# Matmuls with unread results in the attention and in the cycles without a front: an audio tower on one Trainium2 core

## The chip, the cores and the metric

The kernel runs on one core of one Trainium2 chip. The metric is the device time of one execution in microseconds (us). Six units matter here: TensorE (PE for its matmuls, PEld for its weight loads), VectorE (DVE), ScalarE (ACT), GpSimd (POOL), SyncE (SP, which issues the plain DMAs), and the DMA engines. TensorE's clock is granted at one of two levels, 1.2 and 2.4 GHz; the profile tells the granted clock of a stretch as a share of 2.4 GHz.

## What is computed

The input is 32 batches of 100 channels by 512 tokens, in float32. Each batch goes through:

```python
h = layer_norm(conv1d(x, embed_w))                     # 100 -> 128 channels, 7 taps
for layer in range(8):                                 # the tower
    y = layer_norm(depthwise_conv(h, 7 taps))
    h = h + gamma * (gelu(y @ W1.T + b1) @ W2.T + b2)  # 128 -> 384 -> 128
h = layer_norm(h)
h = h + linear_attention(layernorm(h))                 # 8 heads, elu + 1
h = h + experts(layernorm(h))
```

`experts` scores every token against two lists of 128 keys per head (8 heads), takes the best 8 of the 64 sums of each head, and so has 64 of 16384 experts per token. Each expert is a row of 128 "down" weights and a row of 128 "up" weights: `out = sum_k softmax_k * gelu(token . down_k) * up_k`.

## The kernel before

**Units of work.** A tile is 128 tokens; a batch has 4 tiles. Four batches are a group, and there are 8 groups (`QUADS`): group 0 runs by the plan `HEAD`, groups 1 to 6 are one hardware loop over the plan `BODY` (`Fori`), group 7 runs by `TAIL`. The queues of all engines are written out in the same order, cycle by cycle.

**Cycle and slot.** A slot is one head of one tile: 8 experts for each of 128 tokens. POOL fetches them with 8 indirect DMAs (`gather`, L486), one per expert, each of which brings a row of "down" and "up" for 128 tokens into the buffer `ring`, which has 7 slots (`RING`). A cycle is two slots, so a tile takes 4 cycles. `HEAD` and `BODY` have 56 cycles (14 tiles), `TAIL` 64 (16 tiles): 456 cycles, 912 slots, 7296 gathers.

**What follows a gather.** VectorE forms the 8 dot products of a slot (`dots`, L1378). ScalarE applies gelu to a pair of slots (L938), VectorE multiplies by the softmax weights (`val`, L1392). VectorE adds up half of the "up" rows (`apply`, L1399 and L1401). ScalarE scales the other half in place (`scale_rows`, L947), and TensorE adds these up in PSUM (`sum_rows`, L679, 512 columns into `bank_u`). POOL may fetch into a slot of the ring again when `row_summed` and `applied` of the slot's last use have come, and when the list of experts is there (`chosen`): a gather of slot s waits for the row sum of slot s - 7.

**The front.** While the experts of one batch run, the tower and the attention of the next are made, one of 12 stages per cycle (`plan.front` maps a cycle to batch and stage): embedding, 8 layers, final norm (`LN_ATTN_AT` adds the norm of the attention), attention (`ATTN_AT`, stage 10), last norm (stage 11). In the body the batches give 3, 4, 3 and 4 tiles to the gathers (`sizes=(3, 4, 3, 4)`), so they take 12, 16, 12 and 16 cycles, and a front of 12 stages leaves no cycle free in the one case and 4 in the other. In the body the attention falls on cycles 6, 22, 34 and 50, and the cycles without a front are 8 to 11 and 36 to 39. The head has the attention at 10, 22, 34 and 50 and cycles 36 to 39 without a front. The tail has the attention at 10, 26 and 42, and no front in cycles 0 to 3, 12 to 15, 28 to 31 and 44 to 63. The tower and the attention of the very first batch are made ahead of the cycles, in the prologue, by direct calls of `centre`, `hide`, `qkv`, `kv` and so on.

**Two tiles per group without gathers.** The last tiles of two batches of each group are computed densely, against all experts, in 64 bursts in the next group: `cross` (L700, tokens against "down"), gelu on ScalarE, a mask on VectorE (`gate_burst`, L1325), `gather_up` (L708, gate against "up"), and `add_burst` on VectorE (L1335). The mask is made by `scatter` (L718) in "sets". `plan.first` and `plan.second` say which cycles begin a burst or a set in their middle and at their end; `second_done` finishes, early in cycle c + 1, the burst that `second_begun` started at the end of cycle c.

**Order on TensorE.** `cycle` (from L770 on) writes it out by hand. In a cycle without a front: `second_done` of the cycle before (a `gather_up`, which waits for the masked gate), the row sum of slot 2c - 2, a transpose of the tokens in one cycle of four (`turn`), `dense_begun`, the row sum of slot 2c - 1, `dense_done`, `second_begun`, and the scores for the next cycle. In an attention cycle: the row sum of slot 2c - 2, `qkv`, `second_done`, `kv` (L617, waits for VectorE's elu), `dense_begun`, the row sum of slot 2c - 1, `mix` (L625 and L628), `spread_den` (L633), `attn_out` (L640), `dense_done`, `second_begun`, scores. In the cycle behind an attention (stage 11) both row sums stand first. TensorE works its queue in this order, so a wait holds up all that stands behind it.

PSUM has 8 banks: `bank_a`, `bank_b` and two `bank_c` for the front, two `bank_s` for scores and tokens, `bank_u` for the row sums, `bank_d` for the dense tiles.

Of the kernel before, what the change touches and what calls it, by code (L numbers as in the profile page):

```python
# [15 lines left out]
DIM, INTER, LAYERS = 128, 384, 8  # L16
# [16 lines left out]
LNS = LAYERS + 4  # L33
# [4 lines left out]
STAGES = LAYERS + 4  # L38
# [7 lines left out]
QUAD = 4  # L46
# [117 lines left out]
def build(nc, t, out):  # L164
    with ExitStack() as ctx:
# [335 lines left out]
        def _(pe):  # L501
            mm = nc.tensor.matmul

            def make_embedding():

                pe.wait_ge(first_loaded, 16 * len(FIRST_LOADS))
                pe.wait_ge(masks, 5)
                pe.wait_ge(consts, 1)
                for k in range(TAPS):
                    dst = (bank_a if k < 4 else bank_b)[0:CIN, (k % 4) * DIM:(k % 4 + 1) * DIM]  # L510
                    mm(dst, emb_s[:, :, k], center[:, :], start=True, stop=True)
                mm(bank_u[:, 0:LNS], center[:, :], cb_s, start=True, stop=True).then_inc(emb_made, 1)
                pe.wait_ge(emb_copied, 1)
# [28 lines left out]
            def centre(m, k):  # L542

                if k == 0:
                    pe.wait_ge(x_loaded, at(11, (m + 1) * 16))
                elif k == 1 or k == LN_ATTN:
                    pe.wait_ge(affine, at(12, m * 2 + (1 if k == 1 else 2)))
                elif k == LN_PEER:
                    pe.wait_ge(h2_done, at(13, m + 1))
                for i, p in enumerate(PARTS):  # L550
                    if 2 <= k <= LN_FINAL:
                        pe.wait_ge(added, at(14, m * 2 * LAYERS + (2 * (k - 2) + i + 1)))
                    dst = centred_bank[i][:, 0:SEQ // 2]
                    if k <= LAYERS:
                        src = xin if k == 0 else h
                        for tap in range(TAPS):
                            w = emb_w[:, tap, :] if k == 0 else dw[:, (k - 1) * TAPS + tap, :]
                            last = mm(dst, w, src[:, tap + p.start:tap + p.stop], start=(tap == 0),  # L558
                                      stop=(tap == TAPS - 1))
                    else:  # L560
                        src = {LN_FINAL: hin, LN_ATTN: hf, LN_PEER: h2}[k]
                        last = mm(dst, center[:, :], src[:, p], start=True, stop=True)
                    last.then_inc(centred, 1)
# [73 lines left out]
            def attn_out(m):  # L637

                pe.wait_ge(mix_done, at(22, m + 1))
                mm(bank_c[0][:, :], wo[:, :], mixed[:, :], start=True, stop=True).then_inc(out_made, 1)  # L640
# [123 lines left out]
            def second_done(q, plan, c):  # L764
                if c in plan.second:
                    kind, i = plan.second[c]
                    if kind == "burst":
                        gather_up(q, i)

            def cycle(q, plan, c):  # L770
                b, st = plan.front.get(c, (None, None))
                m = q * QUAD + b if b is not None else None
                k = LN_AT.get(st)

                begun = c > 0 or plan.burst
                late = st in (ATTN_AT, ATTN_AT + 1)
                if late:
                    sum_rows(q, 2 * c - 2)
                if late and st == ATTN_AT + 1:
                    sum_rows(q, 2 * c - 1)  # L780
                if st == ATTN_AT:
                    qkv(m)
                if k is not None:
                    centre(m, k)
                second_done(q, plan, c - 1)
                if begun and not late:
                    sum_rows(q, 2 * c - 2)
                if c % CHUNKS == TURN_AT and c in plan.lists:
                    _, i, _, _, place = plan.lists[c]
                    turn(q, i, place + CHUNKS + 1)  # L790
                if k is not None:
                    variance(m, k)
                if st == ATTN_AT:
                    kv(m)
                dense_begun(q, plan, c)
                if k is not None:
                    spread_std(m, k)
                if begun and not (late and st == ATTN_AT + 1):
                    sum_rows(q, 2 * c - 1)
                if st in MLP_AT:  # L800
                    hide(m, MLP_AT[st])
                if st == LN_ATTN_AT:
                    centre(m, LN_ATTN)
                    variance(m, LN_ATTN)
                    spread_std(m, LN_ATTN)
                if st == ATTN_AT:
                    mix(m)
                    spread_den(m)
                    attn_out(m)
                dense_done(q, plan, c)  # L810
                if st in MLP_AT:
                    project(m, MLP_AT[st])
                second_begun(q, plan, c)
                next_scores(q, plan, c + 1)

# [800 lines left out]
```

## Time and profile before

| | |
|---|---|
| median of 3 runs | 9628.91 us (9626.67 to 9630.45) |
| the profiled execution | 9625.17 us |
| its span, first to last instruction | 9623.4 us |
| mean granted TensorE clock | 0.874 |
| busy: PE / DVE / ACT / POOL | 7877.8 / 7246.3 / 5584.5 / 7146.5 us |
| matmul instructions | 31102 (a float32 matmul runs as two) |
| gathers | 7296 |
| DMA | 1339 MB, 139 GB/s |

The profile is one execution. It gives the start, duration and idle time before every instruction, and what ended that idle time ("<-DVE gate L1325": the multiplication at line 1325 on VectorE). "issue" is idle time that no semaphore in the profile ended. Ends of matmuls are modelled. All times in the rows are counted from the first instruction.

### The profile page before, as it was taken

The numbers are of one execution on the slowest core, as the hardware profiler recorded it, in microseconds if no ns is written. First come the engines' busy times: TensorE is split into PE (matmuls) and PEld (weight loads), VectorE is DVE, ScalarE is ACT, GpSimd is POOL, SyncE is SP. The second block draws the span as 40 slices with busy tenths as digits, with TensorE's granted clock in tenths as the row PEclk, the third lists the DMA queues.
The fourth block names the chain that finished last, engine by engine and source line by source line (L and its number), as shares of the span: only waits on it lengthen the run. The fifth ranks groups of instructions, "written<-read, shape, count | busy, mean of one in ns | idle before, by whom it ended". The sixth has DMA issues, their size and how long they took to land.

```text
span 9623.4 us, 144101 instructions
## 1 busy us (share of the span) xinstructions
PE 7877.8 (82%) x31102; PEld 5648.4 (59%) x31102; DVE 7246.3 (75%) x38149; ACT 5584.5 (58%) x10056; POOL 7146.5 (74%) x7318
## 2 busy tenths in 40 slices
PE   8788787888878788887888878888887888778752
PEld 6556565666656566565666656566565666456530
DVE  3677877778787777888778787777877778777664
ACT  3555565666656566565666656566565666556542
POOL 0777777777777777777777777777777777777777
PEclk8889898899988899898899988899898999789875
DMA  0334445445554545555455555545555455454443
GB/s 29 106 106 131 131 138 149 148 142 151 148 148 149 142 147 150 148 152 149 147 148 147 150 148 148 151 142 149 147 147 153 147 144 149 143 144 134 138 129 101
DMA packets 983195, 1339.45 MB, mean 139 GB/s; under 512 B 599121, under 2 KB 730578, under 8 KB 967570
## 3 DMA queue, kind: packets, MB, share of 16 engines
q0 software_dynamic: 350208, 956.77, 34.4%
q1 hardware_dynamic: 632082, 373.03, 13.6%
q8 instruction: 273, 4.47, 0.2%
q14 instruction: 632, 5.18, 0.2%
HBM read 1203.41 MB, written 126.62 MB: 138 GB/s over the span
## 4 chain that ended last, share of the span: by engine, by line
PE 32%; POOL 30%; DVE 17%; issue 14%; ACT 5%; DMA 1%; DVEq 0%; POOLq 0%; SPq 0%; ACTq 0%
POOL ring L486 30%; PE bank_a L558 5%; PE bank_c L558 4%; DVE ring L1378 3%; PE bank_u L679 3%; PE bank_d L700 3%; PE bank_s L645 2%; PE bank_c L590 2%; PE bank_d L718 2%; PE bank_b L570 2%; PE bank_a L599 2%; DVE half_u L1215 2%; PE bank_b L599 1%; DVE half L1210 1%; PE bank_d L708 1%
## 5 line engine op out<-in xcount | busy, mean ns | idle before, releaser
L486 POOL DMA_INDIRECT ring<-in_experts,expert x7296 | 7144.0, 979 | 2462.9 <-issue 2389.8
L1378 DVE CUSTOM_DVE_ANT_0 ring<-ring,tok 128x128 f32<-128x128 f32 x7296 | 1614.0, 285 | 470.5 <-DMA ring<-in_experts,expert 452.6
L679 PE MATMUL bank_u<-ring,ident 128*128 128x512 f32 x1824 | 1086.0, 685 | 188.5 <-ACT ring L947 137.3
L947 ACT ACTIVATE ring<-ring,val 128x128 f32<-128x128 f32 x3648 | 1147.5, 390 | 57.8 <-DVE val L1392 51.4
L1401 DVE SCALAR_TENSOR_TENSOR acc<-ring,val,acc 128x128 f32<-128x128 f32 x3192 | 901.7, 343 | 12.6 <-DVE val L1392 0.4
L700 PE MATMUL bank_d<-dense_q,down 128*128 128x256 f32 x1792 | 607.2, 470 | 356.1 <-DVE dense_acc L1335 271.8
L938 ACT ACTIVATE gelu<-dot 128x16 f32<-128x16 f32 x456 | 98.3, 216 | 1373.7 <-DVE dot L1378 1372.7
L558 PE MATMUL bank_a<-h,dw 128*128 128x256 f32 x3584 | 858.0, 391 | 5.2 <-issue 5.2
L558 PE MATMUL bank_c<-h,dw 128*128 128x256 f32 x3584 | 815.9, 378 | 0.0
L708 PE MATMUL bank_d<-gate,up 128*128 128x256 f32 x1792 | 559.3, 441 | 299.8 <-DVE gate L1325 299.5
L558 PEld LDWEIGHTS bank_a<-h,dw 128*128 128x128 f32 x3584 | 668.9, 192 | 154.3 <-issue 66.5
L558 PEld LDWEIGHTS bank_c<-h,dw 128*128 128x128 f32 x3584 | 677.7, 189 | 96.6
L970 ACT ACTIVATE staged<-bank_d 128x512 f32<-128x512 f32 x448 | 467.9, 1044 | 442.6 <-PE bank_d L718 435.0
L718 PE MATMUL bank_d<-hot_a,hot_b 128*128 128x256 f32 x1792 | 552.0, 436 | 167.6 <-DVE hot_b L1311 112.1
L700 PEld LDWEIGHTS bank_d<-dense_q,down 128*128 128x128 f32 x1792 | 372.8, 225 | 525.1 <-DVE dense_acc L1335 263.7
L962 ACT ACTIVATE gate<-bank_d 128x512 f32<-128x512 f32 x448 | 267.6, 597 | 704.2 <-PE bank_d L700 702.2
L570 PEld LDWEIGHTS bank_b<-mean_w,square 128*128 128x128 f32 x3072 | 411.7, 202 | 409.1 <-ACT square L885 334.8
L708 PEld LDWEIGHTS bank_d<-gate,up 128*128 128x128 f32 x1792 | 370.8, 216 | 450.1 <-DVE gate L1325 383.1
L570 PE MATMUL bank_b<-mean_w,square 128*128 128x1 f32 x3072 | 407.1, 253 | 250.9 <-ACT square L885 250.6
L645 PE MATMUL bank_s<-score_w,qc 128*128 128x512 f32 x912 | 573.0, 716 | 30.1 <-ACT tok L953 23.1
L936 ACT ACT_TABLE_LOAD x456 | 585.0, 1283 | 8.1
L1378 DVE DVE_READ_ACCUMULATOR2_ANT dot<- 128x1 f32 x7296 | 582.5, 80 | 0.0
(200 smaller groups left out, 15366.2 us busy)
## 6 DMA issues: line engine op xcount, KB each, us to landing
ring<-in_experts,expert POOLq DMA_INDIRECT x7296
masks_d<-staged SPq DMA_DIRECT2D x112, 1024.0 KB
mask<-masks_d SPq DMA_DIRECT2D x224, 512.0 KB
down<-in_down_t SPq DMA_DIRECT2D x448, 128.0 KB
up<-in_up_b SPq DMA_DIRECT2D x448, 128.0 KB
out<-outt SPq DMA_DIRECT2D x114, 64.0 KB
xin<-in_x SPq DMA_DIRECT2D x32, 200.0 KB
w<-in_w SPq DMA_DIRECT2D x2, 1536.0 KB
```

Source lines behind the costliest of these rows:

```text
L486: pool.indirect_dma_start(ring[:, slot % RING, k, :], None, t["experts"], bass.IndirectOffsetOnAxis(ap=expert[:, g % 2, col:col + 1], axis=0),
L558: last = mm(dst, w, src[:, tap + p.start:tap + p.stop], start=(tap == 0), stop=(tap == TAPS - 1))
L570: last = mm(bank_b[:, i:i + 1], square[:, i * P:(i + 1) * P], mean_w[:, 0:1], start=True, stop=True)
L645: mm(bank_s[place % 2][:, :], src[:, of * P:(of + 1) * P], score_w[:, c * CHUNK:(c + 1) * CHUNK], start=True, stop=False)
L679: mm(bank_u[:, :].rearrange("p (k d) -> p k d", d=DIM), ident[:, :], ring[:, slot % RING, ON_DVE:TOPK, DIM:2 * DIM], start=(head == 0), st ...
L700: last = mm(bank_d[:, a * GROUP:(a + 1) * GROUP], down[:, i % 2, a, :], dense_q[:, :], start=True, stop=True)
L708: last = mm(bank_d[:, 0:GROUP], up[:, i % 2, a, :], gate[:, a, :], start=(a == 0), stop=(a == 1))
L718: last = mm(bank_d[:, i * 2 * NKEY:(i + 1) * 2 * NKEY].rearrange("p (t a) -> p t a", t=2), hot_b[:, j % 2, i, :], hot_a[:, j % 2, 2 * i:2 ...
L936: nc.scalar.preload_act_table(ACT.Gelu_apprx_tanh)
L947: last = activate(up_row, up_row, ACT.Copy, scale=val[:, pair % 2, col:col + 1])
L1378: last = v.tensor_tensor_reduce(ring[:, r, k, 0:DIM], ring[:, r, k, 0:DIM], tok[:, g % 2, 0:DIM], 1.0, 0.0, ALU.mult, ALU.add, d[:, col:co ...
L1401: last = v.scalar_tensor_tensor(out=acc[:, k, :], in0=row, scalar=a, in1=acc[:, k, :], op0=ALU.mult, op1=ALU.add)
```

## The change

`keep_busy(spare, times)` issues matmuls of the identity with the first layer's 128 x 384 `w1` into a bank of PSUM from which nobody reads the result: `bank_b` in the attention (six ahead of `kv`, two between `spread_den` and `attn_out`), `bank_a` in the cycles without a front, `idle` (two ahead of `second_done` where the cycle before has an entry in `plan.second`, three ahead of `dense_begun`, one ahead of `dense_done`, one ahead of `second_begun`). The tail's cycles 0 to 3 are not counted as idle. In the first idle cycle behind a front TensorE also waits, ahead of all this, for the `normed` of that front's last norm.

```diff
@@ -501,6 +501,11 @@
             mm = nc.tensor.matmul
 
+            def keep_busy(spare, times):
+
+                for _ in range(times):
+                    mm(spare[:, 0:INTER], ident[:, :], w1[:, 0, :], start=True, stop=True)
+
@@ -773,6 +778,7 @@
                 k = LN_AT.get(st)
 
                 begun = c > 0 or plan.burst
+                idle = st is None and not (plan.last and c < AHEAD)
                 late = st in (ATTN_AT, ATTN_AT + 1)
@@ -782,6 +788,10 @@
                     qkv(m)
                 if k is not None:
                     centre(m, k)
+                if idle and plan.front.get(c - 1, (0, 0))[1] == STAGES - 1:
+                    pe.wait_ge(normed, at(17, (q * QUAD + plan.front[c - 1][0]) * 2 * LNS + 2 * LNS))
+                if idle and c - 1 in plan.second:
+                    keep_busy(bank_a, 2)
                 second_done(q, plan, c - 1)
                 if begun and not late:
                     sum_rows(q, 2 * c - 2)
@@ -791,7 +801,10 @@
                 if k is not None:
                     variance(m, k)
                 if st == ATTN_AT:
+                    keep_busy(bank_b, 6)
                     kv(m)
+                if idle:
+                    keep_busy(bank_a, 3)
                 dense_begun(q, plan, c)
@@ -806,10 +819,15 @@
                 if st == ATTN_AT:
                     mix(m)
                     spread_den(m)
+                    keep_busy(bank_b, 2)
                     attn_out(m)
+                if idle:
+                    keep_busy(bank_a, 1)
                 dense_done(q, plan, c)
                 if st in MLP_AT:
                     project(m, MLP_AT[st])
+                if idle:
+                    keep_busy(bank_a, 1)
                 second_begun(q, plan, c)
                 next_scores(q, plan, c + 1)
```

## Rows read from the trace of the kernel before

**Rows 1.** The page: busy time of the engines (part 1), and the chain's shares (part 4).
```profile
PE 7877.8 (82%) x31102; PEld 5648.4 (59%) x31102; DVE 7246.3 (75%) x38149; ACT 5584.5 (58%) x10056; POOL 7146.5 (74%) x7318
...
PE 32%; POOL 30%; DVE 17%; issue 14%; ACT 5%; DMA 1%; DVEq 0%; POOLq 0%; SPq 0%; ACTq 0%
```

**Rows 2.** Line 486: ns min/median/max, first and last start; idle before (us, times).
```profile
L486 POOL DMA_INDIRECT ring<-in_experts,expert x7296: 942/949/1469, 223.9 to 9609.4; - x198
...
  issue: 2389.8, 7115
  PE bank_u L679: 51.8, 111
```

**Rows 3.** POOL's waits (us, times, longest), cycles 36 to 39, groups 1, 2, 3, 5, 6.
```profile
POOL ring L486 <- PE bank_u L679: 6.9, 5, 4.6
...
POOL ring L486 <- PE bank_u L679: 8.2, 4, 5.3
...
POOL ring L486 <- PE bank_u L679: 0.6, 2, 0.3
...
POOL ring L486 <- PE bank_u L679: 6.8, 4, 5.3
...
POOL ring L486 <- PE bank_u L679: 0.9, 3, 0.3
```

**Rows 4.** Timeline of POOL, group 1: start us, us, what [idle before].
```profile
2143.54 1.25 POOL L486 DMA_INDIRECT ring<-in_experts,expert  x1 [4.60 <-PE bank_u L679]
```

**Rows 5.** Timeline of PE, group 1, start of cycle 35.
```profile
2141.58 1.98 PE L679 MATMUL bank_u<-ring,ident 128*128 128x512 f32 x4
```

**Rows 6.** Windows: cycle 22 of groups 1, 2, 3, 6; PE, PEld, DVE, ACT, POOL, PEclk.
```profile
1841.30:1874.70 33.40, 23.16 (x61) 14.17 (x61) 20.95 (x93) 10.82 (x19) 25.78 (x26) 0.65 0.38 109
3000.10:3035.30 35.20, 24.89 (x61) 14.96 (x61) 20.95 (x94) 10.87 (x19) 26.97 (x28) 0.60 0.37 109
4159.10:4189.70 30.60, 21.08 (x61) 13.01 (x61) 20.85 (x94) 10.01 (x19) 23.58 (x24) 0.72 0.37 108
...
7625.60:7657.50 31.90, 21.37 (x62) 12.93 (x61) 20.88 (x93) 10.90 (x19) 24.59 (x25) 0.72 0.36 107
```

**Rows 7.** Timeline of PE, group 1, cycle 22 and the start of 23.
```profile
1847.39 1.03 PE L609 MATMUL bank_a<-wkv,xhat 128*128 128x256 f32 x4
1852.51 2.08 PE L708 MATMUL bank_d<-gate,up 128*128 128x256 f32 x4 [4.09 <-DVE gate L1325]
1855.42 2.09 PE L617 MATMUL bank_b<-kvt,act 128*128 128x129 f32 x8 [0.83 <-DVE act L1169]
1858.77 2.07 PE L718 MATMUL bank_d<-hot_a,hot_b 128*128 128x256 f32 x4 [1.26 <-DVE dense_acc L1335]
...
1877.99 1.98 PE L679 MATMUL bank_u<-ring,ident 128*128 128x512 f32 x4
```

**Rows 8.** Windows of group 1 by granted clock: inside cycle 22, inside cycle 34.
```profile
1851.10:1875.00 23.90, 17.21 (x42) 10.83 (x42) 16.85 (x75) 4.93 (x10) 18.41 (x19) 0.50 0.39 112
...
2117.40:2127.50 10.10, 7.88 (x20) 5.29 (x20) 7.76 (x43) 3.64 (x8) 7.72 (x8) 0.50 0.72 180
2127.60:2131.00 3.40, 2.27 (x13) 1.44 (x14) 1.50 (x4) 1.60 (x3) 2.54 (x3) 1.00 0.33 96
```

**Rows 9.** Timeline of PE, group 6, start of cycle 36.
```profile
7939.94 1.58 PE L708 MATMUL bank_d<-gate,up 128*128 128x256 f32 x4 [2.72 <-DVE gate L1325]
7941.31 1.92 PE L679 MATMUL bank_u<-ring,ident 128*128 128x512 f32 x2
```

**Rows 10.** Windows: cycles 36 to 39 of group 1.
```profile
2158.70:2222.50 63.80, 39.55 (x88) 20.05 (x88) 59.25 (x322) 29.13 (x55) 47.89 (x49) 0.74 0.52 150
```

**Rows 11.** Timeline of PE, the last matmuls of the kernel.
```profile
9615.74 3.78 PE L679 MATMUL bank_u<-ring,ident 128*128 128x512 f32 x4 [16.26 <-ACT ring L947]
```

**Rows 12.** The core's span and mean granted clock.
```profile
core 0: 9623.4 us, clock 0.874
```

**Rows 13.** Timeline of POOL, group 6, cycle 38.
```profile
7945.22 0.95 POOL L486 DMA_INDIRECT ring<-in_experts,expert  x1 [0.30 <-issue]
```

## The prediction

> **What bounds the kernel now.** I read the page first. TensorE is busy 82% of the span and POOL 74%, and the chain that ended last gives PE 32% and POOL 30% [rows 1], which looks like a kernel bound by TensorE in places. The view of the gather's line (L486) says otherwise. POOL issues 7296 gathers, the first at 223.9 us and the last at 9609.4: 9385.5 us, or 1286 ns each. A gather itself takes 949 ns in the median, and of POOL's idle time before gathers nearly all is put down to "issue" (2389.8 us in 7115 places, about 0.3 us each in the timelines). On TensorE's row sums (bank_u, L679) POOL waited 111 times, 51.8 us in all, the longest 5.3 [rows 2]. Since 0.3 us would have passed there anyway, 51.8 - 111 x 0.305 = 18 us is the whole time that TensorE costs POOL. So POOL issues gathers without a break from the prologue to the end. Everything else runs behind it on a ring of 7 slots, and what TensorE does matters only where the ring runs out.
>
> The next view is POOL's waits by stretch. The 18 us lie in cycles 36 to 39 of three of the six middle groups (those of the body loop): 6.9, 8.2 and 6.8 us in groups 1, 2 and 5, which less 0.3 per place is 5.4, 7.0 and 5.6; group 4 is like group 3, with none, and group 6 has none either [rows 3]. In group 1 the long wait ends at 2143.54 [rows 4], just behind the first of the two row sums that open cycle 35, after the attention of cycle 34 (2141.58 + 0.99) [rows 5].
>
> Why three groups and not six? The windows of cycle 22, an attention, tell it: 33.4 and 35.2 us at a mean clock of 0.65 and 0.60 in groups 1 and 2 (group 5 is like group 1), but 30.6 and 31.9 us at 0.72 in groups 3 and 6 (group 4 is like group 3) [rows 6]. **The groups with the colder attention are the groups that stall.** In group 1 TensorE ends the K and V projections, stands idle 4.09 us until the gate is multiplied, and the work from 1852.5 runs at half speed [rows 7]; the window says that all 23.9 us from 1851.1 ran at 1.2 GHz, with 17.21 us of matmuls in it [rows 8].
>
> **The change, part by part.** The fillers number 8 in each of 31 attentions (248) and 5 or 7 in each of 80 cycles without a front (22 in the head, 336 in the body, 162 in the tail): 768. Each is 384 columns. A 512-column sum takes 1.98/2 = 0.99 us at 2.4 GHz [rows 7] and 1.92 at 1.2 [rows 9]; by columns a filler is 0.74 or 1.44 us. In all that is 570 to 1100 us, on an engine that is idle 9623 - 7878 = 1745 us [rows 1]. What counts is where it lies.
>
> *Attention, six fillers ahead of `kv`.* They do not stand in the 4.09 us gap: in program order `second_done`, which waits for the gate, is ahead of them, so the clock will fall as before. They start when that matmul ends, about 1854.6. `kv` began at 1855.42 [rows 7]; all at full clock they take 4.4 us (3.6 us late), all at half 8.6 (7.8 late). I take three and three, 6.5 us, 5.7 late, the middle of the two: in cycle 34 of the same group the clock came back after 10.1 us, for 3.4 us, behind matmuls that followed each other without a wait, and in cycle 22, with a wait between nearly all of them, it did not in 23.9 us [rows 8]; the gather-up and the fillers follow each other without a wait. The 1.26 us wait of the next matmul for dense_acc [rows 7] is used up by this. From `kv` on, 17.21 - 2.08 = 15.1 us of matmuls ran at half speed; at full speed they lose half, 7.6 us. Sum: 5.7 - 1.3 - 7.6 = **-3.2 us** in the long form (bounds -5.3 and -1.1, and +6.5 if the clock never returns). The short form is 2.8 us shorter already [rows 6], so there it is -0.4 (bounds -2.5 to +1.7). Cycle 34 has the short form in all six groups, with 10.1 us cold in group 1 [rows 8].
>
> *Attention, two fillers behind `spread_den`.* 1.5 us, beside VectorE's divide, for which `attn_out` waits anyway; the cost is nothing, and 1.5 us if the divide were early.
>
> *Cycles 36 to 39.* VectorE is busy 59.25 of 63.8 us there and TensorE 39.55 at a mean clock of 0.74 [rows 10], so TensorE has 6.1 us free per cycle against 7 x 0.74 = 5.2 of fillers. Two stand ahead of the gather-up, where TensorE waited 2.72 us for the gate: 1.5 to 2.9 us, hidden but for 0.2. The first row sum behind it ran at half speed, 1.92 us [rows 9]; at full clock it ends 0.9 earlier. The three behind that sum delay the second by at most 2.6 us; it is needed later than the sum at the pinch.
>
> *The added wait for `normed`.* VectorE normalises in the cycle before, ahead of the gate multiplication on its own queue, and TensorE's gather-up waits for that gate anyway [rows 9]; cost 0. If it were late, gather-up and both sums, and with them POOL, would wait behind it.
>
> *What does not move.* The prologue calls the attention directly and gets no fillers. At the end two sums take 3.78 us after 16.26 us of idleness [rows 11]; the fillers are done long before, so I count 0 (bound: 1.9 us gained). Filler results land in bank_a and bank_b while nobody reads them; no row prices such a write, and I take 0 between -1 and +1 us. POOL's and SP's queues are not touched.
>
> *Sum.* At the pinch the row sums come -3.2 - 0.4 - 0.9 = 4.5 us earlier in groups 1, 2 and 5. Of their 5.4, 7.0 and 5.6 us of waits, 0.9, 2.5 and 1.1 remain. Saved: 13.5 us, and I take 14; 9625.2 (the profiled execution's own time; its span is 1.8 less) - 14 = 9611. The median of the runs shown stands 3.7 us above that execution; some of that may be one more wait of this kind, so I carry half: **9613**.
>
> *A rule against the row.* The mean clock is 0.874 [rows 12], so 2 x 0.126 x 9623 = 2425 us ran at half speed. The row of POOL's waits lets only 18 us of it count. The Trainium skill (TensorE: Matmul & The Clock Gate, Terms) puts the penalty of throttled time at that time multiplied by the share of the clock withheld; by that the sum would have up to about 1200 us to win, an estimate from that page. No number above uses it.
>
> **The rivals.**
> *A. The pinch does not move.* VectorE is 93% busy in cycles 36 to 39 [rows 10], and the fillers give back what the clock gains (the upper bounds above). For it: the six fillers stand behind the gate, where they fill nothing. Against: cycle 22 alone parts the stalled from the unstalled groups. Time 9620 to 9634.
> *B. Slower: the clock stays at 1.2 GHz behind the gate.* Then `kv` is 7.8 us late, 6.5 after the wait it covers, in cycle 34 just ahead of the pinch. Groups 1, 2 and 5 lose it in full; group 6 has 7945.22 - 7943.23 = 2.0 us in hand [rows 9, 13], of which a release takes 1.0 [rows 4, 5], so it loses 5.5, and groups 3 and 4 at most that: 3 x 6.5 + 3 x 5.5 = 36, time 9665. It decides from about 4 us late. Fillers at half speed would also want 10 us per cycle of the 6.1 free. Against: dense work brought the clock back in cycle 34.
> *C. Much faster: the cold time is on the path.* Half of 2425 us would come off, 8412. The skill's rule named above is this case. POOL's uninterrupted issue speaks against it.
>
> **How the numbers follow.** About 0.2%, 19 us, is what a measurement of this kernel can tell from no change: faster means under 9609.6. Forecast (waits mostly or wholly gone, 9605 to 9620) 0.70; A 0.19; B 0.10; C 0.01. Even with all 18 us gone the time is 9607 to 9611, so only part of the forecast, 0.27, lies below the line; with C, faster 0.28. Slower is B, 0.10; the rest, 0.62, is the same. The range, 9604 to 9634, takes in the forecast with its bound at the end of the kernel, and A; B and C are left out.
>
> **What would show it.** Right: POOL's waits on bank_u near 37 us with no long one in cycles 36 to 39; cycle 22 at most 30.5 us in all six groups with a clock above 0.8; `kv` 3 to 6 us later behind the gate; the gather's mean still 979 ns. Wrong: long waits left in three groups although the clock rose (A); waits in all six groups and clocks near 0.6 in the attention (B); or a change in the gather's own mean, where 1 ns is 7 us and nothing above provides for it.

## The result, and the profile after

| | before | after |
|---|---|---|
| median of 6 runs each | 9627.79 us (9605.46 to 9633.53) | 9590.84 us (9586.08 to 9595.25) |
| ratio, 95% interval | | 0.9966 (0.9953 to 0.9979) |
| the profiled execution, its span | 9625.17, 9623.4 us | 9590.31, 9588.6 us |
| mean granted clock | 0.874 | 0.914 |

The changed kernel is 33 us faster by that ratio (0.0034 x 9628), 20 to 45 us by its interval, and 13 us below the low end of the predicted range. A second set of runs gave 9596.47 against 9621.19, 0.9974 (0.9963 to 0.9985).

The page of the changed kernel, parts 1 and 4, answers to [rows 1]:

```profile
PE 8147.1 (85%) x32638; PEld 5828.6 (61%) x32638; DVE 7240.7 (76%) x38149; ACT 5580.5 (58%) x10056; POOL 7129.3 (74%) x7318
...
POOL 35%; PE 31%; issue 14%; DVE 13%; ACT 5%; DMA 1%; POOLq 0%; DVEq 0%; SPq 0%; ACTq 0%
```

TensorE has 1536 matmul records more (768 float32 fillers, two each) and is busy 269 us longer. The groups of the filler line (operation, count | busy, mean ns) price them:

```profile
L507 PE MATMUL bank_a<-w,ident 128*128 128x384 f32 x1040 | 440.4, 547 | 0.0
L507 PE MATMUL bank_b<-w,ident 128*128 128x384 f32 x496 | 208.1, 572 | 0.0
```

That is 648 us of fillers, so the kernel's own matmuls took 379 us less: they ran at the full clock more often. Yet only 33 us reached the end, because TensorE is not the bound. The gather's line shows what did reach it. First the source view, which answers to [rows 2]:

```profile
L486 POOL DMA_INDIRECT ring<-in_experts,expert x7296: 942/946/1474, 224.9 to 9574.5; - x198
...
  issue: 2395.2, 7135
  PE bank_u L684: 30.5, 97
```

then the same line in the groups of POOL, of the changed kernel (busy, mean ns | idle before, by what ended it):

```profile
L486 POOL DMA_INDIRECT ring<-in_experts,expert x7296 | 7126.8, 977 | 2445.2 <-issue 2395.2 <-PE bank_u L684 30.5 <-DVE acc L1419 15.5
```

and of the kernel before:

```profile
L486 POOL DMA_INDIRECT ring<-in_experts,expert x7296 | 7144.0, 979 | 2462.9 <-issue 2389.8 <-PE bank_u L679 51.8 <-DVE acc L1401 11.9
```

The last gather starts 34.9 us earlier (9609.4 to 9574.5), and the two columns of this line make it up: 17.2 us less of gathers, 17.7 us less of idleness. The waits on the row sums, less 0.305 us for each place, fell from 17.9 to 30.5 - 97 x 0.305 = 0.9 us. That is the part that was predicted. **The gathers themselves became shorter, which was not** (how much of that belongs to the change, the repeats below tell).

Cycles 36 to 39 of group 1 in the changed kernel: POOL's wait on the row sums there (us, times, longest; [rows 3] had 6.9, 5, 4.6), then TensorE's window, which answers to [rows 10].

```profile
POOL ring L486 <- PE bank_u L684: 0.3, 1, 0.3
```
```profile
2148.00:2211.50 63.50, 49.86 (x147) 26.87 (x146) 59.30 (x322) 29.90 (x58) 48.51 (x50) 0.95 0.52 154
```

The clock went from 0.74 to 0.95, TensorE is 10 us busier, VectorE works as long as before. Now the attention, cycle 22 of groups 1, 2, 3 and 6 (windows cut as in [rows 6]), and cycle 34 of group 1:

```profile
1836.60:1867.70 31.10, 22.37 (x77) 13.76 (x77) 21.09 (x94) 11.73 (x19) 23.79 (x25) 0.89 0.37 108
2988.20:3021.20 33.00, 24.62 (x77) 14.63 (x77) 21.08 (x93) 11.50 (x19) 25.22 (x26) 0.82 0.37 109
4138.70:4171.60 32.90, 24.45 (x77) 14.54 (x77) 21.03 (x93) 11.58 (x19) 25.08 (x26) 0.82 0.37 109
...
7594.20:7625.70 31.50, 22.86 (x78) 13.89 (x77) 20.93 (x94) 11.74 (x19) 24.10 (x25) 0.89 0.39 113
...
2099.40:2127.10 27.70, 21.27 (x77) 13.19 (x77) 19.60 (x89) 10.72 (x18) 21.21 (x22) 0.94 0.50 139
```

Cycle 34 of group 1 in the kernel before:

```profile
2107.40:2137.80 30.40, 21.16 (x61) 12.92 (x61) 19.52 (x89) 10.72 (x18) 23.11 (x24) 0.72 0.51 138
```

The window of cycle 22 is shorter in groups 1 and 2 and 2.3 us longer in group 3. That is not the attention. These windows begin with the end of cycle 21 (its last `cross` and the scores) and leave that part of cycle 22 out. In group 3 this end of cycle 21 ran at half speed after the change, as the first line of each pair shows (the last `cross` of cycle 21, then the first row sum of cycle 22 and of cycle 23; the kernel before, then the changed kernel):

```profile
4159.30 1.13 PE L700 MATMUL bank_d<-dense_q,down 128*128 128x256 f32 x4 [1.20 <-ACT staged L970]
...
4161.53 1.12 PE L679 MATMUL bank_u<-ring,ident 128*128 128x512 f32 x2
...
4192.84 1.98 PE L679 MATMUL bank_u<-ring,ident 128*128 128x512 f32 x4
```
```profile
4139.66 2.07 PE L705 MATMUL bank_d<-dense_q,down 128*128 128x256 f32 x4 [1.21 <-ACT staged L988]
...
4143.80 1.13 PE L684 MATMUL bank_u<-ring,ident 128*128 128x512 f32 x2
...
4173.95 1.98 PE L684 MATMUL bank_u<-ring,ident 128*128 128x512 f32 x4
```

An attention cycle and the cycle behind it start with a row sum, so cycle 22 is better counted from row sum to row sum: 31.3 us before and 30.2 after in group 3. So counted, it took 33.3 us in groups 1, 2 and 5 and 31.3 to 31.4 in groups 3, 4 and 6 before, and 29.9 to 30.3 in all six after. From here on the lengths of cycles are counted in this way. Cycle 34 went from 31.7 or 31.8 us to 29.1 in every group. How, TensorE's timeline of cycle 34 shows (start, duration; the changed kernel, then the kernel before):

```profile
2109.60 2.08 PE L713 MATMUL bank_d<-gate,up 128*128 128x256 f32 x4 [4.10 <-DVE gate L1343]
2111.47 4.65 PE L507 MATMUL bank_b<-w,ident 128*128 128x384 f32 x12
2115.95 1.05 PE L622 MATMUL bank_b<-kvt,act 128*128 128x129 f32 x8
...
2124.67 1.13 PE L645 MATMUL bank_c<-shift,wo 128*128 128x512 f32 x2 [0.60 <-DVE shift L1212]
```
```profile
2117.62 2.07 PE L708 MATMUL bank_d<-gate,up 128*128 128x256 f32 x4 [4.09 <-DVE gate L1325]
2120.52 2.09 PE L617 MATMUL bank_b<-kvt,act 128*128 128x129 f32 x8 [0.83 <-DVE act L1169]
...
2133.59 2.07 PE L640 MATMUL bank_c<-shift,wo 128*128 128x512 f32 x2 [1.40 <-DVE shift L1194]
```

The fillers do not fill the 4.1 us gap, which stays, and the matmul behind it still runs at half speed. They follow it without a wait, and the clock returns while they run: six at full speed would take 4.4 us, they took 4.65. `kv` begins 6.35 us behind the gather-up's start where it began 2.90 behind (3.45 later), and `attn_out` 8.72 behind `kv` where it was 13.07 (4.35 sooner). `kv` and `attn_out` themselves take half their time; the other 1.8 of the 2.7 us are won from `attn_out` on, at full instead of half speed.

### The profile page after: what moved, and what is told of

The parts are those of the page before. It is cut to its first block, busy times and chain, and to the rows that moved or that the text cites. A ratio compares the mean times of both kernels' runs of the same rounds, so it can differ in the third digit from the quotient of the medians.

```text
span 9588.6 us, 147176 instructions
## 1 busy us (share of the span) xinstructions
PE 8147.1 (85%) x32638; PEld 5828.6 (61%) x32638; DVE 7240.7 (76%) x38149; ACT 5580.5 (58%) x10056; POOL 7129.3 (74%) x7318
## 4 chain that ended last, share of the span: by engine, by line
POOL 35%; PE 31%; issue 14%; DVE 13%; ACT 5%; DMA 1%; POOLq 0%; DVEq 0%; SPq 0%; ACTq 0%
POOL ring L486 35%; PE bank_a L563 4%; PE bank_c L563 4%; PE bank_u L684 2%; DVE ring L1396 2%; PE bank_s L650 2%; PE bank_d L705 2%; PE bank_c L595 2%; PE bank_d L713 2%; PE bank_b L575 2%; PE bank_d L723 2%; PE bank_a L604 1%; PE bank_b L604 1%; DVE half_u L1233 1%; PE bank_b L507 1%
## 5 line engine op out<-in xcount | busy, mean ns | idle before, releaser
L486 POOL DMA_INDIRECT ring<-in_experts,expert x7296 | 7126.8, 977 | 2445.2 <-issue 2395.2
L684 PE MATMUL bank_u<-ring,ident 128*128 128x512 f32 x1824 | 1021.4, 647 | 150.8 <-ACT ring L965 108.4
L705 PE MATMUL bank_d<-dense_q,down 128*128 128x256 f32 x1792 | 562.1, 442 | 268.0 <-DVE dense_acc L1353 195.7
L713 PE MATMUL bank_d<-gate,up 128*128 128x256 f32 x1792 | 522.6, 418 | 244.7 <-DVE gate L1343 244.7
L723 PE MATMUL bank_d<-hot_a,hot_b 128*128 128x256 f32 x1792 | 516.4, 413 | 108.2 <-DVE hot_b L1329 80.0
L705 PEld LDWEIGHTS bank_d<-dense_q,down 128*128 128x128 f32 x1792 | 352.2, 212 | 407.0 <-DVE dense_acc L1353 224.6
```

What stands on the lines that cost most here:

```text
L486: pool.indirect_dma_start(ring[:, slot % RING, k, :], None, t["experts"], bass.IndirectOffsetOnAxis(ap=expert[:, g % 2, col:col + 1], axis=0),
L684: mm(bank_u[:, :].rearrange("p (k d) -> p k d", d=DIM), ident[:, :], ring[:, slot % RING, ON_DVE:TOPK, DIM:2 * DIM], start=(head == 0), st ...
L705: last = mm(bank_d[:, a * GROUP:(a + 1) * GROUP], down[:, i % 2, a, :], dense_q[:, :], start=True, stop=True)
L713: last = mm(bank_d[:, 0:GROUP], up[:, i % 2, a, :], gate[:, a, :], start=(a == 0), stop=(a == 1))
L723: last = mm(bank_d[:, i * 2 * NKEY:(i + 1) * 2 * NKEY].rearrange("p (t a) -> p t a", t=2), hot_b[:, j % 2, i, :], hot_a[:, j % 2, 2 * i:2 ...
```

## The experiments

**Repeats.** The kernel before and the changed one, several times on other chips: how far does each profile vary?

> The kernel before, run again with another profile, to see how far its two parts vary by themselves. Theory S (only POOL's waits on the row sums changed; the 17 us less in the gathers' own time is chance of one execution): the gathers' own time of this profile lies anywhere between 7125 and 7145 us, so that 7127 or so is as likely as 7144. Theory G (the gathers' own time is a property of the kernel, and the fillers shortened it): 7144 us within 5. Both: waits on bank_u beyond 0.3 us each of 5 to 25 us, in those groups alone whose cycle 22 lasts longer than about 32 us; time ratio 1.000 within 0.001.

> The changed kernel again, beside the kernel before on the same chip. Waits: POOL loses under 3 us on the row sums where the kernel before loses 17. Gathers' own time: theory S says 7125 to 7145 us, anywhere; theory G in the narrow form that the six profiles so far allow (cycles 8 to 15 and 36 to 43 of the six middle groups take 1500 us of gathers with fillers in the cycles without a front, 1507 to 1512 without, and the rest varies by itself) says 1500 +- 2 in those cycles again. Time: 17 us of waits and 7 of gathers make 24, a ratio of 0.9975. If the whole 35 us of the first comparison are the change, the ratio is 0.9964.

> One more profile of the kernel before, to part waits from gathers: the two profiles so far have 7144 and 7133 us of gathers and 17.9 and 17.1 us of waits. S (gathers vary by themselves, the change takes only waits): gathers 7125 to 7145 us, waits 10 to 35. G (fillers shorten the gathers by some 9 us): gathers 7135 to 7145.

> One more profile of the changed kernel: so far 7127 and 7132 us of gathers and 1 and 0 us of waits. S: gathers 7125 to 7145 us. G: 7125 to 7133. Both: waits under 3 us.

> As the third profile of the kernel before. Over the four, S expects a mean within 4 us of the mean of the changed kernel's four, G a mean 7 to 11 us above it.

> As the third profile of the changed kernel. In cycles 12 to 15 of the six middle groups the gathers took 378.5 and 377.9 us before and 373.9 and 372.3 after: G expects under 375 here and over 377 in the kernel before, S no such parting.

| profile | span | waits on row sums | gathers |
|---|---|---|---|
| before: first, e1, e9, e11 | 9623.4, 9611.4, 9618.8, 9625.9 | 17.9, 17.0, 24.6, 25.9 | 7144.0, 7133.0, 7131.0, 7136.5 |
| changed: first, e5, e10, e12 | 9588.6, 9594.4, 9585.9, 9588.9 | 0.9, 0.0, 0.5, 0.4 | 7126.8, 7132.5, 7125.7, 7124.9 |
| difference of means | -30.4 | -20.9 | -8.6 |

(Waits here and below: total less 0.305 us per place, at least 0.) The waits carry 20.9 of 30.4 us and are apart in every profile. The gathers carry 8.6, and single profiles overlap (7131.0 against 7132.5). Of the 17.2 us of the first pair most was chance: the median gather took 949 ns in the first profile of the kernel before and 946 in every other profile of any kernel here. Its 5433 plain gathers, those of at most 0.96 us, took 948.4 ns on average, those of the second profile 946.0, which makes 13 us. In the means of four that is 3.3 of the 8.6, so some 5 us of gathers belong to the change. One stretch is apart in all eight: the gathers of cycles 12 to 15, summed over the six middle groups, took 378.5, 377.9, 377.9 and 379.0 us before and 373.9, 372.3, 372.8 and 372.1 after, 5.6 us less on average. About 1 us is left over.

**Which fillers?** Those of the attention alone, then those of the cycles without a front alone.

```diff
-                idle = st is None and not (plan.last and c < AHEAD)
+                idle = False
```

> Fillers in the attention alone (six ahead of kv, two behind spread_den), none in the cycles without a front. S: the pinch of cycles 36 to 39 is relieved by the attention of cycle 34, which took 27.7 us after the change and 30.4 before, so the waits shrink to under 6 us of the 18 and the time lies 12 to 20 us under the kernel before. G: as S, and the gathers' own time falls to about 7135 if the attention does half of it. Rival (the cycles without a front do it, since their clock went from 0.79 to 0.95): the waits stay at 12 to 25 us.

```diff
-                    keep_busy(bank_b, 6)
-                    keep_busy(bank_b, 2)
```

> Fillers and the added wait in the cycles without a front alone. S: the attention of cycle 34 stays at 30.4 us and cycle 22 keeps its two forms, so waits of 12 us or more stay in two or more of the six groups, and the time lies within 8 us of the kernel before. Rival: waits under 6 us, time 12 to 20 us under the kernel before. G: whatever the waits, the gathers' own time falls to about 7135 if these cycles do half of it.

| | us | ratio | waits | gathers |
|---|---|---|---|---|
| attention only | 9606.78 | 0.9985 (0.9976 to 0.9994) | 3.8 | 7142.4 |
| cycles without a front only | 9614.54 | 0.9996 (0.9987 to 1.0005) | 21.4 | 7127.6 |

The attention's fillers take 13 us of waits away (17.0 in the profile of before taken beside them), and 13 us of time went with them (9619.68 to 9606.78). The others alone leave the waits where they were, with a time that is not apart from no change. With the attention's they take the last 3.8 us of waits. Their gathers are shorter (7127.6 against 7142.4), in one profile each.

**Which attention?** Only cycle 22 of the body, then only cycle 34, both with `idle = False`:

```diff
-                    keep_busy(bank_b, 6)
+                    keep_busy(bank_b, 6 if c == 22 and plan.burst and not plan.last else 0)
...
-                    keep_busy(bank_b, 2)
+                    keep_busy(bank_b, 2 if c == 22 and plan.burst and not plan.last else 0)
```

> Fillers in the attention of cycle 22 of the six middle groups alone. My step as predicted (cycle 22 is what parts the groups): waits under 6 us. As the profile after the change speaks, in which cycle 22 still lasts 31 to 33 us and the cycle-34 attention is the one that got shorter: waits of 8 to 25 us stay, and the time lies within 8 us of the kernel before. The gathers' own time: S anywhere from 7125 to 7145, G about 7142.

> Fillers in the attention of cycle 34 of the six middle groups alone. The theory that cycle 34 does it (30.4 us before, 27.7 after, just ahead of the pinch): cycle 34 lasts 27.8 us in all six groups and each wait shrinks by 2.7 us or more, which leaves under 7 us of waits in sum and a time 8 to 14 us under the kernel before. My step as predicted (cycle 34 gives 0.4 us, cycle 22 does it): cycle 34 lasts about 30 us and 12 us or more of waits stay.

Cycle 22 alone: 9612.17 (0.9994, 0.9985 to 1.0003), and 15.2 us of waits stayed, in five groups. Cycle 34 alone: 9614.01 (0.9993, 0.9984 to 1.0002), and 10.9 us of waits stayed, in the three groups with the long form of cycle 22; that lies between the two expectations. The pinch needs both; the prediction's sum laid nearly all on the first.

The traces show why, if TensorE's time is followed from cycle 22 to the row sums behind cycle 34 at which POOL waits (us, each group of the body):

| profile, groups | cycle 22 | 23 to 33 | cycle 34 | 22 to 34 | waits per group |
|---|---|---|---|---|---|
| before (first), 1, 2, 5 | 33.3 | 231.8 | 31.7 to 31.8 | 296.8 to 296.9 | 5.4 to 7.0 |
| before (first), 3, 4, 6 | 31.3 to 31.4 | 227.9 to 228.0 | 31.7 to 31.8 | 290.9 to 291.1 | 0 |
| changed (first), all | 29.9 to 30.3 | 231.7 to 231.9 | 29.1 | 290.6 to 291.3 | 0 to 0.5 |
| cycle 22 only, all | 30.0 to 30.4 | 231.7 to 232.0 | 31.7 to 31.8 | 293.5 to 294.2 | 0 to 4.3 |
| cycle 34 only, 3, 4, 5 | 33.2 to 33.3 | 231.8 to 231.9 | 29.1 | 294.1 to 294.3 | 2.1 to 5.8 |
| cycle 34 only, 1, 2, 6 | 30.8 to 31.2 | 227.1 to 228.0 | 29.2 to 30.7 | 287.4 to 289.9 | 0 |
| fillers in the gap (below), all | 29.2 to 32.2 | 226.0 to 226.1 | 30.1 to 30.9 | 286.0 to 289.2 | 0 |
| twelve fillers (below), all | 32.7 to 34.2 | 229.9 to 231.8 | 32.9 to 34.4 | 295.6 to 300.2 | 3.0 to 10.5 |

The groups of before that did not wait were 5.9 us ahead of the others, but only 2.0 of them in cycle 22; 3.9 came in cycles 23 to 33. In the groups that waited the change wins 3.1 to 3.2 us in cycle 22 and 2.7 in cycle 34 and leaves cycles 23 to 33 in the long form. That brings them to where the others were, and moves the others hardly at all. Why cycles 23 to 33 take the one or the other length was not tested.

**Is it TensorE or POOL that sets the end?** Two runs go beyond the change in TensorE's favour and against it. The six fillers put into the gap, ahead of the wait for the gate:

```diff
+                if st == ATTN_AT:
+                    keep_busy(bank_b, 6)
                 second_done(q, plan, c - 1)
...
-                    keep_busy(bank_b, 6)
                     kv(m)
```

> As the changed kernel, but the six fillers of the attention stand ahead of second_done, so that they fill the 4.09 us in which TensorE waits for the gate, and kv is not held up by them. Cycle 22 lasts 28 to 30 us (31 to 33 with the change) and cycle 34 under 27, at a clock above 0.95. S (POOL bounds; only its waits can be won): the waits are under 1 us and the time is within 5 us of the changed kernel. Rival (TensorE's speed counts beyond the waits): 10 us or more under the changed kernel.

and twelve instead of six:

```diff
-                    keep_busy(bank_b, 6)
+                    keep_busy(bank_b, 12)
                     kv(m)
```

> As the changed kernel with twelve fillers ahead of kv in place of six. S with the price that the prediction set (a delay counts once it is over what the group has in hand, 1 to 4 us at the pinch after the change): each attention is about 4 us longer, waits of 10 to 40 us come back in all or most groups, and the time is 10 to 40 us over the changed kernel. Rival (fillers beside VectorE's work are hidden): within 5 us of the changed kernel.

In the gap: 9594.16 (0.9974, 0.9965 to 0.9983), waits 0, the same time as the changed kernel beside it (9596.47). What was expected of its attention did not come. The first two windows of cycle 34 (groups 1 and 2; 27.7 and 27.8 us with the fillers behind the gate):

```profile
2103.80:2133.10 29.30, 24.33 (x77) 15.24 (x77) 19.57 (x90) 10.72 (x18) 22.47 (x23) 0.83 0.50 139
3257.10:3285.80 28.70, 22.80 (x77) 13.83 (x77) 19.53 (x90) 10.72 (x18) 21.94 (x23) 0.88 0.51 140
```

Counted from row sum to row sum, cycle 34 took 1.0 to 1.8 us longer than with the fillers behind the gate, and cycle 22 took 1.7 to 2.3 longer in four groups. TensorE's timeline of the first shows the place:

```profile
2109.77 4.03 PE L507 MATMUL bank_b<-w,ident 128*128 128x384 f32 x12
2114.03 1.13 PE L713 MATMUL bank_d<-gate,up 128*128 128x256 f32 x4 [0.22 <-DVE gate L1344]
2116.94 2.09 PE L622 MATMUL bank_b<-kvt,act 128*128 128x129 f32 x8 [1.78 <-DVE act L1188]
```

The gap is full and the gather-up runs at full clock, but then TensorE stands 1.78 us for VectorE's `act`, and `kv` runs at 1.2 GHz. Fillers behind the gate cover that wait. But the cycles between the attentions ran 5.7 us shorter (226.0 to 226.1 against 231.7 to 231.9), so over cycles 22 to 34 TensorE came out 3 us ahead of the changed kernel's first profile, on average over the groups. That this bought no time says that TensorE had no more to give there.

Twelve fillers: 9651.43 (1.0032, 1.0019 to 1.0044), 55 us over the changed kernel, with the clock no lower (0.915 over the span). POOL's waits on the row sums in this run:

```profile
POOL ring L486 <- PE bank_u L684: 90.3, 134, 7.8
```

That is 90.3 - 134 x 0.305 = 49 us of 55, with 3 to 10.5 us in all six groups; 10 to 40 in sum had been expected. This is what rival B foretold, with another cause for the delay: six fillers too many at full speed, not six at half. The kernel pays for TensorE's time only once the ring runs out, and then it pays in full.

**What makes a gather longer?** In the kernel before, most gathers take 0.95 us and some 1.2. Both engines at one place of it (the lines between are left out):

```profile
3974.37 0.95 POOL L486 DMA_INDIRECT ring<-in_experts,expert  x1 [0.30 <-issue]
...
3975.34 0.69 DVE L1325 TENSOR_TENSOR gate<-gate,mask 128x512 f32<-128x512 f32 x1 [0.27 <-ACT gate L962]
3975.62 1.23 POOL L486 DMA_INDIRECT ring<-in_experts,expert  x1 [0.30 <-issue]
```

The long gather starts 0.28 us into VectorE's gate multiplication, whose two operands both lie in SBUF, and ends 0.28 us late. The trace has 211 gathers that start 0.08 to 0.45 us behind the start of such a multiplication. They take 1.08 to 1.42 us, the longer the earlier they start, and every one of them ends 0.82 or 0.83 us after the multiplication's end. Two edits to the changed kernel try that: a short multiplication, which leaves most of the gate unmasked, and one of the same length with one operand in PSUM, which leaves the gelu out of the result.

```diff
-                v.tensor_tensor(g, g, mask[:, i // 2 % 2, :, a:a + 2, :].rearrange("p u a t -> p a u t"), ALU.mult)\
-                    .then_inc(gated_d, 1)
+                m = mask[:, i // 2 % 2, :, a:a + 2, :].rearrange("p u a t -> p a u t")
+                v.tensor_tensor(g[:, :, 0:1, :], g[:, :, 0:1, :], m[:, :, 0:1, :], ALU.mult).then_inc(gated_d, 1)
```

> The changed kernel with VectorE's gate multiplication cut to the first 16 of 256 tokens of each half (448 times 128x32 in place of 128x512; the rest of the gate goes on unmasked). Theory L (a gather that POOL issues while VectorE works on two operands in SBUF takes longer; gathers beside the gate multiplication took up to 1.23 us where the median is 0.95): the gathers' own time falls by 30 to 75 us from 7127, and the time by as much, since POOL bounds it. Rival (the long gathers stand beside VectorE by chance, or any VectorE work does it): under 10 us.

```diff
-                v.tensor_tensor(g, g, mask[:, i // 2 % 2, :, a:a + 2, :].rearrange("p u a t -> p a u t"), ALU.mult)\
-                    .then_inc(gated_d, 1)
+                m = mask[:, i // 2 % 2, :, a:a + 2, :].rearrange("p u a t -> p a u t")
+                crossed_in = bank_d[:, :].rearrange("p (a u t) -> p a u t", a=2, t=STAGED)
+                v.tensor_tensor(g, crossed_in, m, ALU.mult).then_inc(gated_d, 1)
```

> The changed kernel with VectorE's gate multiplication taking its first operand from PSUM (the scores ahead of the gelu, so the gelu is left out of what follows) in place of SBUF, at the same size and place. L, if it hangs on two operands from SBUF: the gathers' own time falls by 30 to 75 us as with the small gate. L, if any VectorE instruction that writes SBUF does it: under 10 us.

The groups of the gather and of the gate multiplication, of the second:

```profile
L486 POOL DMA_INDIRECT ring<-in_experts,expert x7296 | 7062.3, 968 | 2462.7 <-issue 2394.1 <-PE bank_u L684 48.4 <-DVE acc L1420 17.4
...
L1345 DVE TENSOR_TENSOR gate<-bank_d,mask 128x512 f32<-128x512 f32 x448 | 307.8, 687 | 71.4 <-ACT gate L980 57.0 <-issue 4.8 <-DVE acc L1420 3.9
```

and of the changed kernel, the multiplication (its gather stands above):

```profile
L1343 DVE TENSOR_TENSOR gate<-gate,mask 128x512 f32<-128x512 f32 x448 | 308.7, 689 | 67.7 <-ACT gate L980 51.0 <-issue 8.7 <-DVE acc L1419 2.0
```

VectorE's instruction is as long as before (687 against 689 ns), 448 of them; where one operand lies differs (and, with it, the values), and the gathers lost 64.5 us. Of the gathers that start 0.08 to 0.45 us into one of these multiplications, 179 here, none is longer than 0.96 us. With the short one (190 ns) they lost 47.3 (7079.5). The times were 9542.12 with PSUM (0.9914, 0.9885 to 0.9943) and 9539.31 with the short one (0.9911, 0.9882 to 0.9940). The kernel that reads PSUM kept 16 us of waits and the one with the short multiplication none, about the difference between their gathers (17 us). Against the changed kernel, 64.5 us less of gathers and 15 more of waits make 49, and the time is 48.7 us less (9590.84 to 9542.12).

**A faster kernel.** If an operand in PSUM is all it takes, ScalarE can write its gelu there:

```diff
-                activate(gate[:, :, :].rearrange("p a t -> p (a t)"), bank_d[:, :], ACT.Gelu_apprx_tanh)\
+                activate(bank_d[:, :], bank_d[:, :], ACT.Gelu_apprx_tanh)\
                     .then_inc(gelu_done, 1)
...
-                v.tensor_tensor(g, g, mask[:, i // 2 % 2, :, a:a + 2, :].rearrange("p u a t -> p a u t"), ALU.mult)\
+                made = bank_d[:, :].rearrange("p (a u t) -> p a u t", a=2, t=STAGED)
+                v.tensor_tensor(g, made, mask[:, i // 2 % 2, :, a:a + 2, :].rearrange("p u a t -> p a u t"), ALU.mult)\
                     .then_inc(gated_d, 1)
```

> The changed kernel with the gelu of the dense tiles written back into bank_d, so that VectorE's gate multiplication reads its first operand from PSUM; the whole computation is kept. L (a gather beside a VectorE operation on two operands in SBUF is held up): gathers' own time 7060 to 7070 us as with the gate from PSUM, waits on the row sums up to 20 us since POOL comes round sooner, time 9540 to 9548 us. Rival (the gain there came from the gelu that was left out, which let something else run): gathers above 7110 us, time within 10 us of the changed kernel.

and the same edit in the kernel before, without fillers:

> The kernel before with the same gelu in PSUM and no fillers. L: gathers' own time 7065 to 7080 us. Waits: POOL's round is about 9 us per group shorter, and the pinch had nothing in hand in three groups of six, so 45 to 75 us of waits in place of 17 to 26, and a time of 9595 to 9620 us: without fillers TensorE gives most of the gain back. Rival (TensorE has enough in hand): waits under 30 us, time 9550 to 9570.

| | us | ratio | waits | gathers |
|---|---|---|---|---|
| gelu in PSUM, with fillers | 9543.61 (9529.92 to 9558.84) | 0.9915 (0.9901 to 0.9928) | 25.8 | 7067.2 |
| gelu in PSUM, no fillers | 9583.19 (9566.09 to 9589.08) | 0.9956 (0.9942 to 0.9970) | 54.8 | 7061.3 |

The first beats both kernels, by 79 us the kernel before, run beside it, and by 47 the changed one's first six runs; its waits are a little over the 20 us that were expected. Its timeline shows both kinds of operand side by side:

```profile
3967.39 0.69 DVE L1325 TENSOR_TENSOR hot_a<-key_iota,col_a 128x512 f32<-128x512 f32 x1
3967.73 1.17 POOL L486 DMA_INDIRECT ring<-in_experts,expert  x1 [0.30 <-issue]
...
3970.20 0.69 DVE L1344 TENSOR_TENSOR gate<-bank_d,mask 128x512 f32<-128x512 f32 x1
3970.56 0.95 POOL L486 DMA_INDIRECT ring<-in_experts,expert  x1 [0.30 <-issue]
```

Beside `hot_a`, whose operands still both lie in SBUF, a gather takes 1.17 us (`hot_b` follows beside the same gather); beside the gate multiplication, begun as far into it, 0.95. The pair also shows what the fillers are worth once POOL is faster: 40 us by the medians (9583.19 to 9543.61). The two profiled executions (9581.47 and 9558.84, the slowest of its five) lie 22.6 us apart, which is 29 us of waits less 5.9 of gathers. The kernel without fillers did better than expected: its waits lie in the forecast of 45 to 75, its time below the 9595 to 9620, as half of the gain stayed.

## Why the prediction missed

It said 9613 and no change that can be measured as the likeliest; the time was 9591, and faster.

- **"POOL issues gathers without a break": held.** A TensorE that came to the pinch 3 us earlier bought nothing (the gap run), less room was paid through waits (twelve fillers: 49 of 55 us). Rival C fell. By the rows, 2 x 0.126 x 9623 = 2425 us ran at half speed before and 2 x 0.086 x 9589 = 1649 after, 776 less; TensorE's own matmuls took 379 us less, and the time fell by 33. The Trainium skill (TensorE: Matmul & The Clock Gate, Terms) puts the penalty of throttled time at that time multiplied by the share of the clock withheld, which for 776 us is 388, an estimate from that page. The trace agrees for TensorE's own matmuls (379); little of it lay on the path to the end.
- **"The gathers with the colder attention stall": half right.** In the four profiles of before, all 13 groups with the long form of cycle 22 (33.1 to 33.3 us) waited, 1.9 to 8.3 us; of the 11 with the short form (30.8 to 31.4), four waited, 1.4 to 3.1 us. But the short form stands for more than cycle 22: cycles 23 to 33 were 3.9 us shorter with it in the first profile, and warming cycle 22 alone did not bring that. It left 15 us of waits, in five groups.
- **"-3.2" for the long form: right in size, by luck.** Cycle 22 lost 3.1 to 3.2 us in groups 1, 2 and 5. In group 1 `kv` came 4.7 us late, not 5.7 (15.40 us behind the cycle's first row sum instead of 10.71), since the clock came back after some two fillers, not three; and the rest of the cycle gained 7.9, not 1.3 + 7.6 = 8.9. The two misses cancel. The forecast of at most 30.5 us held from row sum to row sum (29.9 to 30.3); in the windows that it was given for, which take in the end of cycle 21, it failed (31.1 to 33.0).
- **"-0.4" for the short form: mis-sized.** Cycle 22 lost 1.2 to 1.4 us in groups 3, 4 and 6, and cycle 34 lost 2.6 to 2.7 in all six, where `kv` came 3.45 us late. Over cycles 22 to 34 TensorE won 5.6 to 6.0 us in groups 1, 2 and 5, where the two attentions had been set at 3.6.
- **"Saved: 13.5, and I take 14": this term failed.** All of the waits went: 17.0 us in that pair, 20.9 by the means of four. In rows of one execution they looked like 18 us; over four they are 17.0 to 25.9.
- **"The gather's mean still 979 ns": this term failed too.** It was set at nothing, with the remark that 1 ns is 7 us; it fell to 977. Of the 21 us between the 9611 set for the profiled execution and its 9590, the gathers are 17.2, the waits 3.0, the rest 0.7. Some 5 of the 17.2 belong to the change; 13 are the execution that the sum started from, in which the plain gathers were 2 to 3 ns longer than in any other profile. So more than half of the miss in that pair is chance, which the sum did not allow for. By the means of four the time fell by 30.4 us, where 14 was set: 6.9 of the difference are waits, 8.6 gathers (3.3 of them chance again).
- **"I carry half" of 3.7 us: wrong by about 1 us.** The changed kernel's median stands 0.5 us above its profiled execution. The offset before was the spread of a kernel whose waits vary.
- **Costs set at nothing: held in the sum.** The added wait and the writes to unread banks show no price: the waits are gone and the last gather's lead of 34.9 us is there whole at the end of the span (34.8). The last sums still take 3.73 us, behind 13.34 us of idleness, against [rows 11].

What stays open is what makes the gathers shorter, beyond this: the windows of POOL in cycles 12 to 15 sum to these two lines, before and after (six groups).

```profile
sum 495.54, POOL 378.50; mean POOL 63.08
```
```profile
sum 490.93, POOL 373.91; mean POOL 62.32
```

A gather that starts beside a gate multiplication grows by up to some 0.5 us or not at all, by where it stands to one. Counted as what a gather takes over 0.95 us when it ends 0.82 us (within 0.03) behind the end of a multiplication, this growth was 58.5 to 64.2 us in the four profiles of before and 53.8 to 56.1 in the four of the changed kernel, 6 us less on average, about what the change is worth on the gathers. So they met less often. That a faster TensorE moved them apart is argued; no run shifted the place by itself. Nor do the fillers in the cycles without a front suffice: with them alone cycles 12 to 15 took 374.0 us, but with them in the gap run 377.2 and in the run with twelve 376.7.

## What to carry to other kernels

Price a busy-keeping instruction by the engine that sets the end: 776 us less of cold clock were worth some 30 us here, and six fillers too many cost 55. Cut the windows of a stretch at the same instruction of each copy: a window that took in the end of the cycle before hid that the attention had become shorter in every group. Where an engine issues without a break, its own instruction time is a term of the sum with thousands of copies, so look for what stretches it (compare long and short copies in the timeline) before setting it to nothing. Repeat the profile of before: the waits of a pinch varied by half from one execution to the next, and in one execution the plain gathers were 2 to 3 ns longer, 13 us in all.

## What the hardware showed that was not expected

An elementwise multiplication on VectorE with both operands in SBUF lengthened a gather issued by POOL beside it, from 0.95 to as much as 1.42 us: whenever it started (0.08 to 0.45 us into the multiplication), it ended 0.82 or 0.83 us behind the multiplication's end, 211 times of 211. With one operand in PSUM, at the same 687 ns, it did not, and 7296 gathers took 64.5 us less. The Trainium skill (SBUF — State Buffer, SBUF: two separate sides) says that VectorE and GpSimd share a port pair, held for a whole instruction by a VectorE operation with two SBUF inputs, against a GpSimd operation that reads SBUF. The runs agree with that as far as they go: the gathers are late by the multiplication's end, and stop being late once one input is elsewhere. That it is the reading of the list of experts, which lies in SBUF, that has to wait was not tested.

Fillers into a gap, ahead of a wait, did not make the shortest attention: the engine was warm into the gather-up, then fell to 1.2 GHz behind the next wait of 1.78 us. Those behind the gap covered that wait, and the cold stretch was only the one matmul and up to some two fillers. Yet behind the attention with fillers in the gap the cycles up to the next one ran 5.7 us shorter; why is not shown.
